# A decoder layer on one core: the opening projections go to four banks, VectorE's steps take another order, and the weight split is cut in two

## What was changed

In the opening the query-key projections of the four tiles go to banks 2, 3, 4 and 5 and the value projections to banks 0, 1, 6 and 7, all eight ahead of the rest. The first piece of the weight split covers the query and key columns, the second the value and output columns; both stand behind the token split on VectorE. VectorE's, ScalarE's and GpSimd's steps for the four tiles take the order of the new list. Sequences 1 to 3 keep their banks and their order.

```diff
+        def qk_bank(t, i):
+            return (2, 3, 4, 5)[i] if t == 0 else 2
+        def v_bank(t, i):
+            return (0, 1, 6, 7)[i] if t == 0 else 0
...
-        OPENING = [("x",)] + [(kind, 0) for kind in FEATURES[0:4]]
-        for i in range(NT):
-            OPENING += [(kind, i + 1) for kind in FEATURES[0:4] if i + 1 < NT] + [(kind, i) for kind in FEATURES[4:]] \
-                + ([("split", i - 1)] if i >= 1 else [])
+        OPENING = [("x",)] + [("project qk", i) for i in range(NT)] + [("project v", i) for i in range(NT)]
+        OPENING += [("square", 0), ("variance", 0), ("square", 1), ("variance", 1), ("deviation", 0), ("normalise", 0), ("affine", 0),
+                    ("square", 2), ("variance", 2), ("deviation", 1), ("normalise", 1), ("affine", 1),
+                    ("square", 3), ("variance", 3), ("deviation", 2), ("normalise", 2), ("affine", 2), ("split", 0),
+                    ("deviation", 3), ("normalise", 3), ("affine", 3), ("split", 1), ("vcopy", 0), ("vcopy", 1), ("split", 2),
+                    ("vcopy", 2), ("vcopy", 3)]
         OPENING += [("split", NT - 1)] + [("vs", g) for g in range(3)] \
...
         def _(act):
-            act.wait_ge(wch, 3)
-            act.copy(WSh[:, :, 0:3 * D], raw[:, 0:2, 0:3 * D]).then_inc(w_hi, 1)
...
                 if s == ("x",):
+                    act.wait_ge(wch, 3)
+                    act.copy(WSh[:, :, 0:2 * D], raw[:, 0:2, 0:2 * D]).then_inc(w_hi, 1)
                     act.wait_ge(ld_w, 16 * N_LDW)
-                    act.copy(WSh[:, :, 3 * D:], raw[:, 0:2, 3 * D:]).then_inc(w_hi, 1)
+                    act.copy(WSh[:, :, 2 * D:], raw[:, 0:2, 2 * D:]).then_inc(w_hi, 1)
...
         def _(dve):
-            dve.wait_ge(w_hi, 1)
-            dve.tensor_tensor(WSl[:, :, 0:3 * D], raw[:, 0:2, 0:3 * D], as32(WSh[:, :, 0:3 * D]), ALU.subtract).then_inc(w_lo, 1)
...
-                if s == ("affine", 0):
-                    dve.wait_ge(w_hi, 2)
-                    dve.tensor_tensor(WSl[:, :, 3 * D:], raw[:, 0:2, 3 * D:], as32(WSh[:, :, 3 * D:]), ALU.subtract).then_inc(w_lo, 1)
+                if s == ("x",):
+                    for n, cols in enumerate((slice(0, 2 * D), slice(2 * D, 4 * D))):
+                        dve.wait_ge(w_hi, n + 1)
+                        dve.tensor_tensor(WSl[:, :, cols], raw[:, 0:2, cols], as32(WSh[:, :, cols]), ALU.subtract).then_inc(w_lo, 1)
...
         def _(pe):
-            pe.wait_ge(w_lo, 1)
...
             def project_qk(t, i):
                 pe.wait_ge(xt_lo, t + 1)
-                if started(t, i, 1):
+                if t >= 1:
                     pe.wait_ge(sq_ok, NT * t + i)
+                elif i == 0:
+                    pe.wait_ge(w_lo, 1)
...
             def project_v(t, i):
-                if started(t, i, 1):
+                if t == 0:
+                    pe.wait_ge(w_lo, 2)
+                if t >= 1:
                     pe.wait_ge(v_out, NT * t + i)
-                if t >= 1:
                     pe.wait_ge(qT_ok, 8 * (t - 1) + (4 if i < 2 else 6))
```

More of the change, by code:

```diff
@@ L492, in others_first @@
             return [ds for ds in steps if ds[1][0] not in LATE] + [ds for ds in steps if ds[1][0] in LATE]
-        FEATURES = ("project qk", "project v", "vcopy", "square", "variance", "deviation", "normalise", "affine")
-        OPENING = [("x",)] + [(kind, 0) for kind in FEATURES[0:4]]
-        for i in range(NT):
-            OPENING += [(kind, i + 1) for kind in FEATURES[0:4] if i + 1 < NT] + [(kind, i) for kind in FEATURES[4:]] \
-                + ([("split", i - 1)] if i >= 1 else [])
+        OPENING = [("x",)] + [("project qk", i) for i in range(NT)] + [("project v", i) for i in range(NT)]
[4 more added lines that the diff above has]
+                    ("vcopy", 2), ("vcopy", 3)]
         OPENING += [("split", NT - 1)] + [("vs", g) for g in range(3)] \
@@ L767, in values_copy @@
                     act.wait_ge(vs_ok, QUADS * t)
-                act.copy(Vn[:, i, :], bank(0, D)).then_inc(v_out, 1)
+                act.copy(Vn[:, i, :], bank(v_bank(t, i), D)).then_inc(v_out, 1)
             def squares(t, i):
@@ L775, in squares @@
                     act.wait_ge(nrm_ok, NT * t + i - 1)
-                act.copy(cen[:, i % 2, :], bank(2)).then_inc(cen_ok, 1)
-                act.activation(feat[:, i, :], bank(2), ACT.Square).then_inc(sq_ok, 1)
+                act.copy(cen[:, i % 2, :], bank(qk_bank(t, i))).then_inc(cen_ok, 1)
+                act.activation(feat[:, i, :], bank(qk_bank(t, i)), ACT.Square).then_inc(sq_ok, 1)
             def deviation(t, i):
@@ L1536, in _ @@
             pe.wait_ge(const_dve, 3)
-            pe.wait_ge(w_lo, 1)
             def project_qk(t, i):
                 pe.wait_ge(xt_lo, t + 1)
-                if started(t, i, 1):
+                if t >= 1:
                     pe.wait_ge(sq_ok, NT * t + i)
+                elif i == 0:
+                    pe.wait_ge(w_lo, 1)
                 rows = slice(P * i, P * i + P)
                 for c in range(KC):
-                    mm = split3(pe, bank(2), xt_h[:, c, rows], xt_l[:, c, rows], WSh[:, c, 0:2 * D], WSl[:, c, 0:2 * D],
+                    mm = split3(pe, bank(qk_bank(t, i)), xt_h[:, c, rows], xt_l[:, c, rows], WSh[:, c, 0:2 * D], WSl[:, c, 0:2 * D],
                                 c == 0, c == KC - 1)
@@ L1557, in project_v @@
                 for c in range(KC):
-                    mm = split3(pe, bank(0, D), xt_h[:, c, rows], xt_l[:, c, rows], WSh[:, c, 2 * D:3 * D],
+                    mm = split3(pe, bank(v_bank(t, i), D), xt_h[:, c, rows], xt_l[:, c, rows], WSh[:, c, 2 * D:3 * D],
                                 WSl[:, c, 2 * D:3 * D], c == 0, c == KC - 1)
```

## What the kernel has to compute

```python
q = (hidden_states @ Wq.T).reshape(b, t, HEADS, FEAT)    # 16 heads of 16
k = (hidden_states @ Wk.T).reshape(b, t, HEADS, FEAT)
v = (hidden_states @ Wv.T).reshape(b, t, HEADS, HD)
def _feature_map(x, gamma, beta):
    xn = (x - mean(x)) / sqrt(var(x) + LN_EPS) * gamma + beta
    # squares of xn and its pair products: phi(q).phi(k) = (xn_q . xn_k)^2 / 16
...
y = causal linear attention of phi(q), phi(k), v; y @ Wo.T
x = _layernorm(x + y)                        # then cross attention, then 8 experts, 2 per token
```

## Where the time went without the edit

| | |
|---|---|
| time, median of 3 runs | 1341.96 us (1336.73 to 1345.72) |
| the profiled execution: its own time, its span | 1343.06 us, 1341.3 us |
| mean granted TensorE clock | 0.951 |
| TensorE busy | 1188.4 us, 89% |
| VectorE busy | 745.2 us, 56% |
| ScalarE busy | 593.6 us, 44% |
| GpSimd busy | 700.1 us, 52% |
| first matmul, first turn (from the span's start) | 13.97 us, 49.94 us |

### One profiled run, no edit

How to read it: one execution, slowest core, us unless ns; L and a number is a source line. 1 busy time by engine, 2 the same in 40 slices (tenths; PEclk the granted TensorE clock), 3 DMA queues, 4 the chain that set the end, 5 groups by cost and what they waited for, 6 DMA issues and landing times.

```text
span 1341.3 us, 19028 instructions
## 1 busy us (share of the span) xinstructions
PE 1188.4 (89%) x6456; PEld 696.4 (52%) x6456; DVE 745.2 (56%) x1364; ACT 593.6 (44%) x1033; POOL 700.1 (52%) x621
## 2 busy tenths in 40 slices
PE   4388898856999999999999999999999899999990
PEld 3254565533555545555555555555555356666660
DVE  5655857547236664555684467654657754433325
ACT  3366756632444464344644435643544423222222
POOL 1354737331358776577787577695777221311112
PEclk9599998886899999999999999999999999999995
DMA  5492000010000010000110000000001831211105
GB/s 170 148 327 90 2 1 1 1 50 26 0 0 1 1 50 1 1 1 0 35 32 17 1 1 1 25 32 1 1 1 62 281 115 44 76 42 39 45 24 188
DMA packets 33133, 64.84 MB, mean 48 GB/s; under 512 B 4349, under 2 KB 22526, under 8 KB 32768
## 3 DMA queue, kind: packets, MB, share of 16 engines
q1 hardware_dynamic: 23328, 32.41, 7.6%
q10 hardware_dynamic: 6304, 22.76, 5.4%
q0 software_dynamic: 3408, 8.46, 1.8%
HBM read 53.06 MB, written 28.51 MB: 61 GB/s over the span
## 4 chain that ended last, share of the span: by engine, by line
PE 71%; DVE 13%; issue 5%; ACT 5%; DMA 4%; ACTq 1%; POOL 1%; SPq 0%; POOLq 0%; DVEq 0%
PE PS L1772 15%; PE PS L1783 12%; PE PS L1675 10%; PE PS L1840 9%; DVE mxp L1405 5%; PE PS L1858 5%; DMA xt_raw<-in_xt 3%; PE PS L1688 3%; PE PS L1594 2%; PE PS L229 2%; PE PS L1573 2%; PE PS L1584 2%; PE PS L230 2%; PE PS L231 2%; PE PS L1849 1%
## 5 line engine op out<-in xcount | busy, mean ns | idle before, releaser
L682 POOL TENSOR_TENSOR acc<-acc,PX 128x1024 f32<-128x1024 f32 (+1 forms) x165 | 392.6, 2379 | 127.5 <-ACT PX L955 118.3
L955 ACT ACTIVATE PX<-PS 128x1024 f32<-128x1024 f32 (+1 forms) x208 | 212.3, 1025 | 257.7 <-PE PS L1772 254.5
L1405 DVE TENSOR_REDUCE mxp<-PS 128x2 f32<-128x804 f32 x256 | 242.1, 990 | 123.5 <-PE PS L1688 122.6
L1783 PE MATMUL PS<-PX,V 128*64 128x512 f32 (+1 forms) x832 | 207.8, 609 | 0.2 <-ACT PX L955 0.2
L1840 PE MATMUL PS<-W,XBT 128*128 x312 | 147.1, 595 | 1.1 <-ACT XBT L987 0.8
L731 POOL DMA_INDIRECT Y<-yb,goal_u x39 | 38.3, 982 | 202.5 <-DVE yb L1487 196.5
L620 POOL TENSOR_SCALAR_AFFINE_SELECT A<-A 128x128 f32<-128x128 f32 x256 | 85.8, 350 | 105.8 <-ACT A L836 103.0
L836 ACT ACTIVATE A<-PS 128x512 f32<-128x512 f32 (+3 forms) x256 | 97.1, 447 | 64.8 <-PE PS L1584 58.3
L1772 PE MATMUL PS<-QH,KH 64*128 64x512 f32 (+1 forms) x416 | 102.8, 491 | 3.4 <-ACT PX L955 2.7
L1772 PEld LDWEIGHTS PS<-QH,KH 64*128 64x128 f32 (+1 forms) x416 | 38.3, 181 | 116.0 <-issue 79.7
L1584 PE MATMUL PS<-qT,kT 128*128 128x512 f32 (+3 forms) x256 | 76.5, 376 | 15.9 <-ACT A L836 10.7
(11 more groups left out here) (278 smaller groups left out, 2153.5 us busy)
## 6 DMA issues: line engine op xcount, KB each, us to landing
W<-in_w SPq DMA_DIRECT2D x24, 512.0 KB, 5.3
XB<-XG ACTq DMA_DIRECT2D x39, 130.0 KB, 2.1
yl<-Y SPq DMA_DIRECT2D x8, 512.0 KB, 6.8
X<-in_x SPq DMA_DIRECT2D x1, 2048.0 KB, 11.8
out<-X SPq DMA_DIRECT2D x8, 256.0 KB, 2.1
xt_raw<-in_xt SPq DMA_DIRECT2D x3, 512.0 KB, 4.3
c_raw<-in_ctxt SPq DMA_DIRECT2D x6, 200.0 KB, 2.5
c_raw<-in_ctxt SPq DMA_DIRECT2D x12, 100.0 KB, 2.6
```

The costliest lines, as they stand in the source:

```text
L682: ins = pool.tensor_tensor(sums[0:r], sums[0:r], PX[0:r, (NL * p + t) % NP, :, :], ALU.add)
L955: act.activation(PX[0:r, u % NP, :, :], PS[0:r, score_buffer(u):score_buffer(u) + 2, :], ACT.Exp, scale=XD ** -0.5)\
L1405: dve.tensor_reduce(mxp[:, p % 2, :, v % NT, v // NT:v // NT + 1].rearrange("p a o -> p (a o)"), PS[:, k:k + 2, 0:BW], AX, ALU.max)\
L1783: mm = pe.matmul(PS[rows, 4, :], V[0:LROWS[j], j, P * p + XD * half:P * p + XD * half + XD], PX[0:LROWS[j], u % NP, half, :], start=(j == ...
```

## Timing with the edit

The edit saved 0.52% of the run time.

The changed kernel took 1336.65 us (median of 6 runs, 1334.76 to 1338.60), the kernel before 1344.65 us beside it (6 runs, 1336.73 to 1345.80). The medians are 8.0 us apart; the ratio, estimated over all these runs, is 0.9948, 95% interval 0.9928 to 0.9968, which is 7.0 us less, between 4.3 and 9.7. The direction was as forecast; 9.4 us had been forecast.

A forecast was written before the change was run, and what follows sets the result against it. The prediction took the opening's serial chain of waits, up to the turns at 49.94 us, to set the time: 6.6 + 4.8 - 2.0 = 9.4 us less, turns near 40.5, giving 1332.5 us, range 1325 to 1340.

The forecast's parts named there:

- The start of TensorE: Opening: token split needs no weight copy and fewer columns precede the first product, so TensorE starts near 11.9 us, 2.1 earlier.
- The table load: Opening, behind the square of tile 1: from 25.06 to near 18.5 us, 6.6 us earlier, including TensorE's 2.1.
- From the table load to the turns: Later part of the opening chain: 4.8 us removed (0.6 + 2.3 + 1.2 + 0.7), two waits of 1.0 us added.
- the 0.60 us subtraction: Behind the table load: the weight subtraction at 28.59 us leaves the chain, 0.6 us of the 4.8 saved.
- the waits for small square roots: Behind the table load: these waits leave the chain, 0.7 us of the 4.8 saved.
- The two waits for the squares of tiles 2 and 3: Behind the table load: these squares need the centred buffer back, adding two waits of 1.0 us.
- The clock after the opening: Turns and first scores: TensorE's clock stays at half as before, since TensorE idles again from about 26 to 40 us.
- The way to a slower kernel: First batch's scores: half clock lasts further after longer idle; another 18 us lost against 9 won would give 1351 us.
- The shift to the end: After the turns: loads and waits are tied to that point, so its 9.4 us shift reaches the end whole.

## Review

### Why the prediction was right, and where its terms were off

The claim was: the opening is one serial chain, its end (the first turn, where TensorE begins to transpose the features) moves from 49.94 to about 40.5 us, and that shift reaches the end. The main cause of the 7.0 us is just this: the first turn starts at 40.98 us in place of 49.94. The changed kernel with VectorE held back by ten fills ahead of its last split, so that its turns start at 53.57 us, took 1.0041 times the time of the kernel before (1.0024 to 1.0057), with the rest of the change in place. So nothing else in the change makes it faster.

**The start of TensorE** was forecast at 11.9 us by moving the token split ahead and taking only 1024 of 1536 values per row first. It came at 12.06. With the old weight split put back the first product was at 14.39 and the turns at 44.73.

**The table load**, ScalarE's load ahead of the first square root, which stands behind the square of tile 1, was forecast at 18.5 and came at 17.53. The step that was mis-sized is the pace of TensorE. I took the first products at half clock throughout. In the changed kernel the first six start 0.43 us apart, and from 15.07 us on, without a gap since 12.06, they start 0.23 us apart:

```profile
14.33 0.63 PE L231 MATMUL PS<-WSh,xt_l 128*128 128x512 f32 x1
14.76 0.47 PE L229 MATMUL PS<-WSh,xt_h 128*128 128x512 f32 x1
15.07 0.39 PE L230 MATMUL PS<-WSl,xt_h 128*128 128x512 f32 x1
15.30 0.39 PE L231 MATMUL PS<-WSh,xt_l 128*128 128x512 f32 x1
```

Before, with tile 1 waiting 1.5 us for tile 0's copy and square, that pace lasted until about 23 us. So the query-key tiles in a row saved the wait and, in these executions, a microsecond of slow products as well. How early the pace rises is not the change's doing alone: in the held-back kernel, whose opening is the same up to there, it rose only at about 16.4 us, and the table load stood at 18.19. The Trainium skill, "TensorE: Matmul & The Clock Gate", section "What's actually happening", says that the array's clock is halved by default and that activity releases it; by its section "Wait — 56ns, not 53.3ns?", 512 columns start every 426.7 ns at half clock and every 215.7 ns at full clock. The trace agrees at half clock, with 0.43 us, and nearly so behind it, with 0.23.

**From the table load to the turns** the forecast was 4.8 us less and 2.0 us more, 2.8 in all; measured were 24.88 us before and 23.45 after, 1.4. What was to leave the chain did leave it: one variance, one split, the 0.60 us subtraction and the waits for small square roots. Three things ate the other 1.4 us. The two waits for the squares of tiles 2 and 3, put at 1.0 us each, took 1.2 each. VectorE's small steps grew by about 0.6 us in all, most of it in the scaling of the two variances left on the chain: it took 0.87 and 0.80 us beside GpSimd, and 0.53 before. And from the end of the last normalise to the turns it was 5.4 us before and is 5.8 now, as VectorE has three splits left to do behind it, two of them with a half that runs beside GpSimd's affine. The timeline of the changed kernel shows a wait and the slower steps:

```profile
16.84 0.18 DVE L1064 TENSOR_SCALAR g_var<-g_var 128x32 f32<-128x32 f32 x1
...
22.28 0.69 DVE L1062 TENSOR_REDUCE g_var<-feat 128x32 f32<-128x512 f32 x1 [1.21 <-ACT feat L784]
22.58 1.26 POOL L612 TENSOR_TENSOR feat<-feat,bet 128x512 f32<-128x512 f32 x1
23.00 0.87 DVE L1064 TENSOR_SCALAR g_var<-g_var 128x32 f32<-128x32 f32 x1
...
36.98 1.59 POOL L612 TENSOR_TENSOR feat<-feat,bet 128x512 f32<-128x512 f32 x1
37.38 1.74 DVE L1085 TENSOR_TENSOR QX<-feat,QX 128x512 fp32r<-128x512 f32 x1
...
39.64 0.68 DVE L1085 TENSOR_TENSOR QX<-feat,QX 128x512 fp32r<-128x512 f32 x1
```

A scaling of 32 columns takes 0.18 us alone and 0.87 beside GpSimd, a split of 512 columns 0.68 alone and 1.74 beside it, while the reduction at 22.28 kept its 0.69 us. The Trainium skill, "GPSIMD Engine Reference", section "Key points", says that GpSimd shares its SBUF interfaces with VectorE and contends with instructions that have two SBUF inputs; by the split, which has two, the trace agrees.

**The two errors** nearly cancelled: 1.0 us of gain too little forecast ahead of the table load, 1.4 us too much behind it, turns at 40.98 against 40.5. That the place of the turns was hit within 0.5 us is in part luck.

**How the parts share it.** Each taken back alone moved the turns: the weight split 3.75 us, the one bank for the query-key tiles 2.68, the old order 3.14. The sum, 9.57, is near the 8.96 of the whole, but of the first two 1.1 and 1.3 us are TensorE's slower pace, which differs between executions too. In time these kernels took 0.9969, 0.9962 and 0.9964 of the kernel before, each within 0.002, and the changed kernel 0.9948 and 0.9960 in its two timings. So none of them lost most of the gain, and what each part is worth in time is not resolved.

**The clock after the opening** was forecast as before, half for the turns and first scores, and so it was: the granted clock was 0.50 in the 11 us from the first turn on, before and after, and 0.63 before and 0.59 after in the 9 us behind them. The way to a slower kernel, a longer stretch at half clock that eats the gain, did not come about in the changed kernel. A small form of it came in the kernels with one part taken back, as the next paragraph shows.

**The shift to the end** was forecast as whole, since the loads and waits behind the turns were taken to be tied to them. The traces show the tie. Behind its part of the opening ScalarE issues the nine large transfers to the store XG and casts the tokens of sequence 1. Then the load of sequence 2's tokens is issued, 15.9 us behind the first turn in both kernels, and it shares the DMA engines with those transfers: it takes 44 us. In the chain of waits it stands like this before,

```profile
65.86 44.31 DMA xt_raw<-in_xt
```

and like this after:

```profile
56.89 43.56 DMA xt_raw<-in_xt
```

It lands 9.7 us earlier, at 100.45 in place of 110.17, and the layer norm of sequence 0 follows 37.5 to 37.6 us behind the landing in the two profiles of each kernel and in the held-back one. In the three kernels with one part taken back the load took 45.0 to 45.3 us, TensorE then waited 1.8 to 3.2 us (0.3 to 1.8 in the others), and a stretch at half clock followed: in the 20 us that begin 60 us behind the first turn the granted clock was 0.83 to 0.91, against 1.00 in the other five profiles, and that layer norm came 39.1 to 40.5 us behind the landing. So in those profiles, one of each kernel, the shift of the turns lost 2 to 5 us on its way to that layer norm; in the changed kernel it lost nothing there.

In time, 7.0 us (4.3 to 9.7) were measured of 9.0. One pair of profiles ended with 5.7 us between them, a second pair with 8.9. The 3 us that the first pair lost between the first block and the end of the cross attention belong to that execution of the kernel before: it needed 800.4 us there, a second one of the same kernel 804.8, the changed kernel 804.4 and 804.5. Its granted clock was 1.00 around 670 and 1040 us, where the second had 0.95, and 0.64 against 0.53 between 298 and 345 us. In all four profiles TensorE waits in the cross attention for 2.3, 2.1 and 1.5 us, near 661, 847 and 1025 us in the kernel before. Behind such a gap 3 to 7 us at half clock can follow. They followed one of the three in that first profile, all three in the second one of the same kernel, and three and two in the two of the changed kernel.

That the mean gain is the whole 9 us is not shown: a second timing of both kernels gave 0.9960 (0.9942 to 0.9978), 5.4 us with at most 7.8, while ten more runs of the kernel before beside it came out at 1.0014 and made it 7.5 us. What takes the last one to three microseconds, if anything does, stays open. It could be that executions with few half-clock stretches are rarer in the changed kernel: in that timing a mean granted clock of 0.955 or more came in 5 of 23 runs of the kernel before and in 1 of 12 of the changed one, which is too few to tell.

### What to carry to other kernels

In an opening, list what the first product truly needs and let only that stand before it: half of a weight split, the tokens beside it, one bank per tile that would otherwise wait. When VectorE's steps are packed closer, price them at the duration they have beside GpSimd (here 0.87 for 0.18 and 1.74 for 0.68 us), not alone. To see whether an earlier opening reaches the end, find in the chain of waits the transfer that binds what follows, here a load of 44 us, and see whether its issue moves along. And before a few microseconds between two profiles are explained by the change, profile the old kernel once more: one execution here differed from another of the same kernel by 4 us in a stretch that the change did not touch.

### What was not expected of the hardware

- How long TensorE ran before its products came closer together was not the same from execution to execution: 2.7 us of products without a gap from 12.06 us in the changed kernel, 4.0 us from 12.18 in the held-back one, whose opening is the same up to there, and 5.2 us, from 14.39 to 19.64, in the one with the old weight split. Part of what a later start cost here is this.
- The row by window gives a granted clock of 1.00 for 14 to 26 us of the kernel before, while its 512-column products start 0.43 us apart until 22 us. Early in the run the spacing of the products is the better witness.
- Short half-clock stretches come in the middle of a stage in which TensorE is 97% busy (583 of 600 us from 500 to 1100 us), one to three of them in a profile. Each begins within 2 us of the end of a gap in TensorE's work of only 1.5 to 2.3 us, and the same gap in another execution of the same kernel passed without one.
